# Cross-attention, then a routed expert layer, on one core: the seam between the two stages rearranged

## The chip, the cores and the metric

The kernel runs on one core of a Trainium2 chip. The metric is the device time of one execution in microseconds (us); lower is better. A profile shows one execution on five engines: PE (TensorE, with its weight loads as PEld), DVE (VectorE), ACT (ScalarE), POOL (GpSimd) and SP (SyncE, which only issues transfers here).

## What is computed

```python
# x: (8, 512, 512), ctx: (8, 120, 512), 8 experts of 512 x 512 x 512, all f32
def reference(x, ctx, Wk, Wq, Wv, bv, bq, Wo, bo, Wg, bg, W1, b1, W2, b2):
    k = ctx @ Wk.T;  v = ctx @ Wv.T + bv;  q = layernorm(x) @ Wq.T + bq
    x = x + (softmax(q @ k.T / sqrt(512)) @ v) @ Wo.T + bo
    n = layernorm(x)
    e = argmax(softmax(n @ Wg + bg))                  # one expert for each row
    h = gelu(n @ W1[e] + b1[e])                       # of that expert alone
    return x + h @ W2[e] + b2[e]
```

## The kernel before

**Preparation** (to about 113 us). The weights are folded so that the attention of a tile of 128 rows needs few products; on the way the weights of six of the eight experts are split into two 16-bit halves: `high(n)` on ACT (line 698) rounds 64 times the weight, `low(n)` on DVE (line 917) takes the rest. A pair is made for each of 64 weight chunks. They share their memory with the f32 weights, shifted by two chunks, so `high(n)` waits for `low(n-2)`.

**Attention** (about 113 to 224 us) works on 32 tiles of 128 rows, software-pipelined by hand. Each engine runs `step(k)`, and step k handles different tiles: PE transposes tile k, makes the scores of k-1, transposes the probabilities of k-2 and mixes the values of k-3 (lines 1417 to 1427). ACT copies the transposed tile k, normalises k+1, takes the exponentials of k-1 and the squares of k-4. DVE reads the scores of k-1 (`read_scores`), copies the probabilities of k-2 (`pT`), and finishes k-3 (`mixed`). Each engine executes in its written order. The first 8 steps are written out, 16 run in hardware loops, the last are written out again.

**Routing.** Four tiles are a group. For a group POOL computes gate logits (`scale`), DVE picks the expert of each row (`pick_experts`, at the end of step 4n+7), PE ranks the rows (`rank`, step 4n+8), DVE gives each its slot (`place`, step 4n+9), and POOL scatters the rows with indirect DMAs to a buffer in HBM that is ordered by expert (`route`, four DMAs of one tile each). So after attention the rows lie in 39 tiles that each belong to one expert. As the slots of the first groups never change, an early table is made from the first five groups (`early_counts`, `early_table` on DVE, in steps 26 and 27); it gives eight tiles whose rows are already there. The last two experts' weights are still to be split during attention: the 16 late chunks, `high` on POOL (line 605) ahead of the scatters, `low` on DVE. The rows of b1 and b2 are split likewise: four small loads on SP (line 440), a high part on POOL (line 618), and a low part on DVE in step 2 (line 1067).

**Experts** (from about 224 us). For tile j: SP loads the rows into one of 8 buffers; POOL normalises (`xhat`); ACT takes the high half (`x2_high`); DVE takes the rest (`x2_low`); SP transposes both with a DMA; PE multiplies by W1 (`up`, 12 products); ACT takes the gelu and its high half; DVE the rest (`g_low`); a second DMA transposes; PE multiplies by W2 (`down`); DVE adds the residual (`finish`); POOL scatters the result (`send`). The first 8 tiles get their biases from a product on PE; for the other 31 the eight rows of b1 and of b2 are spread over all partitions by 16 more products (`spread_bias`) which ACT copies out of two banks, and the late table, made on DVE once all groups are counted, says which expert a tile has.

**The seam.** PE runs `up_early(0)`, step 33 of attention, `up_early(1)`, step 34, `up_early(2)`, `down_early(0)`, step 36 (rank of the last group) and so on (lines 1515 to 1536). DVE runs `x2_low(0)`, step 33, `x2_low(1)`, `x2_low(2)`, ... (line 1156 on). `xhat` of tile 0 stands on POOL behind the scale of group 6 and behind all transposes of attention, as its one buffer is attention's.

## Time and profile before

| | us |
|---|---|
| median of 3 runs | 478.27 (476.48 to 482.96) |
| the profiled execution | 479.07 |
| its span, first to last instruction | 477.3 |
| PE busy in it | 418.4 (88%) |
| DVE, ACT, POOL busy | 254.6, 201.7, 193.0 |

PE's granted clock was 0.959 of full on average. Busy time overlaps between neighbours on one engine by about 0.1 us, so a pace is read from starts. The slices of the page show PE at nine tenths or more in most of the span, with a dip at about 120 us and another between 215 and 270 us.

### The profile page before, as it was taken

The page shows a single profiled execution, that of the slowest core. Times are in us where ns is not written, and L with a number is a line of the kernel's source. Part 1 is how long each engine was busy: PE and PEld are TensorE (multiplying, and loading weights), DVE is VectorE, ACT ScalarE, POOL GpSimd, SP SyncE. Part 2 cuts the span into 40 slices and gives each one's busy share as a digit, 9 for nine tenths or more (in the row PEclk, how much of TensorE's full clock was granted, in tenths as well). Part 3 has the DMA queues.
Part 4 walks back from the last instruction along what each step waited for, and adds up shares of the span by engine and source line. Part 5 has one row for each costly group of instructions (what it writes and reads, how often), then busy time and mean ns, then how long its engine had stood idle before and what let it go on. Part 6 is the DMA issues. An engine that isn't in the chain of part 4 may idle for free.

```text
span 477.3 us, 8257 instructions
## 1 busy us (share of the span) xinstructions
PE 418.4 (88%) x2083; PEld 224.1 (47%) x2084; DVE 254.6 (53%) x615; ACT 201.7 (42%) x411; POOL 193.0 (40%) x249
## 2 busy tenths in 40 slices
PE   6858999997599999986588799999989999999980
PEld 2355564565476667653133234444434444444430
DVE  0256899675347777896235434444545444544420
ACT  1242356646377777756052445233222332234210
POOL 8000001500116555655155224665556655566420
PEclk9979999999889999998789999999999999999986
DMA  7999975913434549533179778899998889989620
GB/s 248 335 326 384 383 294 187 384 49 115 156 88 147 204 137 331 166 121 116 44 199 204 178 157 171 198 186 191 200 193 184 190 217 176 208 166 210 128 46 0
DMA packets 116006, 90.91 MB, mean 190 GB/s; under 512 B 86630, under 2 KB 86642, under 8 KB 115976
## 3 DMA queue, kind: packets, MB, share of 16 engines
q1 hardware_dynamic: 108735, 70.55, 58.5%
q0 software_dynamic: 6400, 19.71, 11.7%
q10 hardware_dynamic: 840, 0.29, 0.4%
q8 instruction: 14, 0.23, 0.2%
q14 instruction: 17, 0.13, 0.1%
HBM read 50.37 MB, written 21.06 MB: 150 GB/s over the span
## 4 chain that ended last, share of the span: by engine, by line
PE 46%; SPq 16%; DMA 12%; DVE 10%; issue 7%; POOL 4%; ACT 2%; DVEq 0%; ACTq 0%; POOLq 0%
PE bank L1457 15%; PE bank L1460 7%; SPq L486 6%; DMA expert_weights<-in_x 5%; SPq L491 4%; PE bank L1364 4%; PE bank L1314 4%; PE bank L1292 3%; PE bank L1402 3%; DMA ey_bias_split_then_geluT<-work 3%; SPq L466 3%; PE bank L1384 2%; DMA key_bias_then_xn<-in_L_ffn_b 2%; PE bank L1274 1%; SPq L473 1%
## 5 line engine op out<-in xcount | busy, mean ns | idle before, releaser
L1457 PE MATMUL bank<-expert_weights 128*128 x312 | 77.1, 392 | 12.1 <-DMA expert_weights<-key_bias_then_xn 9.6
L1457 PE MATMUL bank<-expert_weights,ey_bias_split_then_geluT 128*128 x312 | 75.1, 384 | 4.0 <-DMA ey_bias_split_then_geluT<-work 3.9
L649 POOL DMA_INDIRECT out_x<-keys_values_then_rows_b x39 | 44.9, 1151 | 79.3 <-DVE keys_values_then_rows_b L1153 71.3
L825 ACT ACTIVATE work<-work 128x512 f32<-128x512 f32 x31 | 19.5, 630 | 109.6 <-DVE work L1208 109.6
L1153 DVE SCALAR_TENSOR_TENSOR keys_values_then_rows_b<-bank,keys_values_then_rows_b 128x512 f32<-128x512 f32 x39 | 27.0, 691 | 71.2 <-PE bank L1460 71.2
L1457 PEld LDWEIGHTS bank<-expert_weights 128*128 128x128 f16 x312 | 30.7, 100 | 52.1 <-issue 19.8
L1457 PEld LDWEIGHTS bank<-expert_weights,ey_bias_split_then_geluT 128*128 128x128 f16 x312 | 30.1, 98 | 43.0 <-issue 10.5
L637 POOL TENSOR_SCALAR work<-keys_values_then_rows_b 128x512 f32<-128x512 f32 x39 | 29.8, 765 | 32.9 <-DVE key_bias_then_xn L1141 31.3
L593 POOL DMA_INDIRECT routed_rows<-work,slot_index x32 | 32.8, 1024 | 23.0 <-DVE slot_index L1017 15.0
L923 DVE SCALAR_TENSOR_TENSOR expert_weights<-expert_weights 128x512 f16<-128x512 f32 (+1 forms) x64 | 41.2, 686 | 1.1 <-ACT expert_weights L702 0.7
L1460 PE MATMUL bank<-expert_weights,ey_bias_split_then_geluT 128*128 x156 | 40.5, 383 | 0.0
L702 ACT ACTIVATE expert_weights<-expert_weights 128x512 f16<-128x512 f32 x48 | 28.9, 628 | 27.3 <-DVE expert_weights L923 27.0
L643 POOL TENSOR_TENSOR keys_values_then_rows_b<-keys_values_then_rows_b 128x512 f32<-128x512 f32 x31 | 39.3, 1267 | 2.5 <-issue 2.4
L1460 PE MATMUL bank<-expert_weights 128*128 x156 | 40.1, 379 | 0.0
L1141 DVE TENSOR_TENSOR key_bias_then_xn<-work,key_bias_then_xn 128x512 f16<-128x512 f32 x39 | 26.7, 686 | 19.0 <-ACT key_bias_then_xn L815 19.0
L1402 PE MATMUL bank<-keys_values_then_rows_b,work 120*128 120x512 f32 (+1 forms) x64 | 36.3, 650 | 0.0
L890 DVE BATCH_NORM_STATS2 stats<-expert_weights 128x6 f32<-128x512 f32 x32 | 20.5, 682 | 29.3 <-DMA expert_weights<-in_x 29.2
L1208 DVE SCALAR_TENSOR_TENSOR work<-bank,work 128x512 f32<-128x512 f32 x31 | 21.4, 692 | 26.7 <-PE bank L1460 26.7
L1384 PE MATMUL bank<-keys_values_then_rows_b,work 128*128 128x128 f32 (+1 forms) x256 | 34.5, 279 | 0.0
L1384 PEld LDWEIGHTS bank<-keys_values_then_rows_b,work 128*128 128x128 f32 x256 | 31.9, 196 | 0.5 <-issue 0.5
L815 ACT ACTIVATE key_bias_then_xn<-work 128x512 f16<-128x512 f32 x39 | 24.0, 615 | 15.3 <-POOL work L637 15.3
L560 POOL TENSOR_SCALAR var_eps_x<-mean_var_x 128x32 f32<-128x32 f32 x1 | 0.7, 704 | 70.1 <-DVE mean_var_x L893 70.1
(184 smaller groups left out, 658.9 us busy)
## 6 DMA issues: line engine op xcount, KB each, us to landing
expert_weights<-in_L_ffn_W SPq DMA_DIRECT2D x14, 1024.0 KB, 10.1
keys_values_then_rows_b<-routed_rows SPq DMA_DIRECT2D x39, 258.0 KB, 3.0
expert_weights<-in_x SPq DMA_DIRECT2D x16, 512.0 KB, 9.1
expert_weights<-in_x SPq DMA_DIRECT2D x24, 256.0 KB, 2.7
routed_rows<-keys_values_then_rows_b POOLq DMA_DIRECT2D x9, 258.0 KB, 10.2
keys_values_then_rows_b<-in_x SPq DMA_DIRECT2D x8, 256.0 KB, 5.0
expert_weights<-in_L_ffn_W SPq DMA_DIRECT2D x8, 256.0 KB, 3.2
work<-in_ctx SPq DMA_DIRECT2D x1, 1920.0 KB, 22.9
```

Source lines behind the costliest of these rows:

```text
L486: sp.dma_start_transpose(x2T[t.half], xn2_split[t.half]).then_inc(x2T_in[t.half], 16)
L593: pool.indirect_dma_start(routed, bass.IndirectOffsetOnAxis(ap=slot_i[:, j:j + 1], axis=0), rows[:, j, :], None).then_inc(sent[j], 16)
L637: nc.gpsimd.tensor_scalar(xn2, rrow[t.buf][:, 0:D], rrow[t.buf][:, D:D + 1], rrow[t.buf][:, D + 1:D + 2], ALU.add, ALU.mult).then_inc(xn2_ ...
L643: nc.gpsimd.tensor_tensor(rrow[t.buf][:, 0:D], rrow[t.buf][:, 0:D], kv[:, bass.ds(ex + b2_at, D)], ALU.add).then_inc(res_ready, 1)
L649: pool.indirect_dma_start(out_rows, ids_of, rrow[t.buf][:, 0:D], None, bounds_check=T - 1, oob_is_err=False).then_inc(out_sent[t.buf], 16)
L702: nc.scalar.activation(w_split[:, bass.ds(n * 2 * D, D)], wall[:, bass.ds((n + GAP) * D, D)], ACT.Copy, scale=WSCALE).then_inc(high_done, 1)
L923: nc.vector.scalar_tensor_tensor(w_split[:, bass.ds(n * 2 * D + D, D)], wall[:, bass.ds((n + GAP) * D, D)], WSCALE, w_split[:, bass.ds(n * ...
L1153: nc.vector.scalar_tensor_tensor(rrow[t.buf][:, 0:D], bank[DOWN_BANK[t.half]][:, :], 1.0 / WSCALE, rrow[t.buf][:, 0:D], ALU.mult, ALU.add) ...
L1384: mm(bank[2 + j % 2][:, 0:P], xnT[j % 2][:, c, :], kv[:, bass.ds(b * (2 * D) + c * P, P)], start=(c == 0), stop=False)
L1402: mm(bank[6 + j % 2][:, :], probT[j % 2], kv[0:K, bass.ds(b * (2 * D) + D, D)], start=True, stop=True)\
L1457: mm(o, a[:, c, :], w_split[:, bass.ds(first + (2 * c + h) * D, D)], start=(c == 0 and h == 0 and not begun), stop=False)
L1460: last = mm(o, a[:, C + c, :], w_split[:, bass.ds(first + 2 * c * D, D)], start=False, stop=(c == C - 1))
```

## The change

- The early table is made from four groups (16 tiles), in steps 23 and 27 (`early_counts`, `early_table`), not from five.
- All 32 attention steps are written out; no engine loops in attention.
- The 16 late `high` parts move from POOL to ACT, one behind each of 16 steps (`HIGH_AT`); the `low` parts go where `LOW_AT` says.
- `pick_experts` moves from the end of step 4n+7 to step 4n+8, behind `read_scores`.
- The small bias loads are issued ahead of the second half of the x tiles; their low part on DVE moves from step 2 to step 6.
- `xhat` of tiles 0 to 3 writes to two buffers that are free earlier (`xn2_early`); POOL runs it for tiles 0 and 1 around the scatter of group 5, for 2 and 3 around that of group 6.
- At the seam DVE and ACT run step 32 behind the halves of tile 0 and step 33 behind those of tile 1; PE ranks group 6 behind `up_early(0)`.
- The 16 `spread_bias` products take three banks and stand behind tiles 5, 6 and 7 (6, 6, 4), not four behind each of 4 to 7.

```diff
-NEARLY_GROUPS = 5
+NEARLY_GROUPS = 4
...
+SPREAD_BANK = (4, 5, 7)
+SPREADS = {5: (3, 3), 6: (3, 3), 7: (2, 2)}
+HIGH_AT = {8: (48,), 9: (49,), 12: (50,), 13: (51,), 16: (52,), 17: (53,), 18: (54,), 20: (55,), 21: (56,), 23: (57,),
+           24: (58,), 25: (59,), 27: (60,), 28: (61,), 29: (62,), 30: (63,)}
+LOW_AT = {10: (48, 49), 14: (50, 51), 18: (52, 53), 19: (54,), 22: (55, 56), 24: (57,), 25: (58,), 26: (59,), 28: (60,),
+          29: (61,), 30: (62,), 31: (63,)}
...
# SP
                     sp.wait_ge(pre_dve, copies("dve"))
+                    sp.wait_ge(bias_parts, 2)
+                    for row in (0, LO_ROW):
+                        for m, b in enumerate((b1, b2)):
+                            sp.dma_start(b_stage[row:row + E, D * m:D * (m + 1)], b).then_inc(b_in, 16)
                 load_x(u, u)
             load_expert(E - 2, w_late)
-            sp.wait_ge(bias_parts, 2)
-            for row in (0, LO_ROW):
...
# POOL
-            highs_by_group = (2, 2, 2, 2, 4, 4)
...
             def xhat(t):
                 wait_apart(pool, row_in[t.buf], 16 * t.turn + 16, pool_waits)
-
-                wait_apart(pool, x2l_done, t.j, pool_waits)
...
+                if isinstance(t.j, int) and t.j <= C:
+
+                    need(pool, x2l_done, t.j - 1 if t.j < C else 0)
+                    if t.j == C:
+                        pool.wait_ge(tx_done, NT)
+                else:
+                    wait_apart(pool, x2l_done, t.j, pool_waits)
...
+            for g in range(2 * NTURN):
+                scale(seq, g, g % 2)
+                if g >= 2:
+                    renumber(seq, g // 2 - 1, g % 2)
+                if g == 2 * NTURN - 3:
+                    xhat(Slot(0))
+                elif g == 2 * NTURN - 2:
+                    step(Slot(0))
+                elif g == 2 * NTURN - 1:
+                    step(Slot(2))
+                route(g, g % 2)
+                if g == 2 * NTURN - 3:
+                    xhat(Slot(1))
+                elif g == 2 * NTURN - 2:
+                    step(Slot(1))
...
# ACT
-            with act.Fori(1, NTURN - 1) as i:
...
+            for k in range(-1, NT):
                 step(k, k % U, k // U)
+                for n in HIGH_AT.get(k, ()):
...
+                    high(n)
...
+            x2_high(Slot(0))
+            step(NT, 0, NTURN)
             nc.scalar.activation(gelu_warm[:, :], half[:, 0:1], ACT.Gelu)
-            x2_high(Slot(0))
+            x2_high(Slot(1))
             step(NT + 1, 1, NTURN)
-            x2_high(Slot(1))
...
# DVE, step
                     read_scores(k - 1, (j - 1) % U)
+                if j % G == 0 and is_tile(k - 8):
+                    pick_experts(c, 2 * turn + (j - 8) // G, (j - 8) // G % 2)
                 if is_tile(k - 2):
...
-                if j % G == G - 1 and is_tile(k - 7):
-                    pick_experts(c, 2 * turn + (j - 7) // G, (j - 7) // G % 2)
...
+            for k in range(NT):
                 step(c, k, k % U, k // U)
...
+                for n in LOW_AT.get(k, ()):
+                    low(n)
+                if k == 6:
+
+                    dve.wait_ge(b_high, 2)
...
             x2_low(Slot(0))
+            step(c, NT, 0, NTURN)
+            x2_low(Slot(1))
             step(c, NT + 1, 1, NTURN)
-            x2_low(Slot(1))
             x2_low(Slot(2))
...
# PE
+            for k in range(NT + 1):
                 step(k, k % U, k // U)
...
             up_early(0, first4)
+            rank(2 * NTURN - 2, 0)
             step(NT + 1, 1, NTURN)
...
+                for _ in range(SPREADS.get(n, (0, 0))[0]):
+                    spread_bias(next(spreads))
                 down_early(n - LAG, first4 if n - LAG < C else last4)
```

## Rows read from the trace of the kernel before

**Rows 1.** Busy time (and instructions) by engine in four stretches.

```profile
core 0: us, PE busy (x) PEld busy (x) DVE busy (x) ACT busy (x) POOL busy (x), PEclk, DMA share, GB/s
113.20:142.40 29.20, 21.14 (x129) 15.79 (x129) 10.93 (x37) 16.56 (x39) 3.04 (x6) 0.88 0.44 140
142.40:216.60 74.20, 70.68 (x470) 49.09 (x469) 59.97 (x226) 53.05 (x137) 44.13 (x71) 1.00 0.56 185
216.60:269.90 53.30, 37.55 (x164) 16.60 (x165) 25.33 (x73) 19.14 (x42) 22.53 (x33) 0.87 0.57 144
269.90:460.00 190.10, 185.88 (x848) 81.54 (x847) 85.73 (x133) 66.09 (x113) 103.34 (x98) 1.00 0.85 180
```

**Rows 2.** Chain that ended last, 112 to 135 us: start, length, what.

```profile
117.86 7.74 DMA key_bias_then_xn<-in_L_ffn_b
...
125.78 1.04 POOL b_b_split L618
...
126.90 1.05 POOL b_b_split L618
```

**Rows 3.** Timeline of PE: transposes of tiles 4, 6, 7, 8, 24, 31.

```profile
123.18 0.60 PE L1377 MATMUL bank<-identity,work 128*128 128x128 f32 x4
...
136.63 0.60 PE L1377 MATMUL bank<-identity,work 128*128 128x128 f32 x4
...
139.51 0.60 PE L1377 MATMUL bank<-identity,work 128*128 128x128 f32 x4
...
142.40 0.60 PE L1377 MATMUL bank<-identity,work 128*128 128x128 f32 x4
...
191.68 0.65 PE L1377 MATMUL bank<-identity,work 128*128 128x128 f32 x4
...
216.57 0.66 PE L1377 MATMUL bank<-identity,work 128*128 128x128 f32 x4 [0.30 <-ACT work L762]
```

**Rows 4.** Waits of ACT, 136 to 217 us: total, times, longest.

```profile
ACT work L777 <- DVE neg_row_max L1026: 20.0, 19, 2.8
```

**Rows 5.** Timeline of ACT: a pair of high parts; one attention step.

```profile
106.69 1.23 ACT L702 ACTIVATE expert_weights<-expert_weights 128x512 f16<-128x512 f32 x2 [1.36 <-DVE expert_weights L923]
...
146.04 0.36 ACT L777 ACTIVATE work<-bank,neg_row_max 128x120 f32<-128x120 f32 x1 [1.63 <-DVE neg_row_max L1026]
...
147.57 0.81 ACT L762 ACTIVATE work<-expert_weights,neg_mean_rstd_x,rstd_x 128x512 f32<-128x512 f32 x1
```

**Rows 6.** Timeline of DVE around the seam.

```profile
209.75 0.17 DVE L1121 TENSOR_SCALAR early_tile_experts<-early_table_scratch 128x8 int32<-128x8 f32 x1
...
219.93 0.74 DVE L1046 SCALAR_TENSOR_TENSOR work<-bank,row_sum_inverses,keys_values_then_rows_b 128x512 f32<-128x512 f32 x1
...
226.31 0.69 DVE L1141 TENSOR_TENSOR key_bias_then_xn<-work,key_bias_then_xn 128x512 f16<-128x512 f32 x1 [2.07 <-ACT key_bias_then_xn L815]
...
236.92 0.68 DVE L1141 TENSOR_TENSOR key_bias_then_xn<-work,key_bias_then_xn 128x512 f16<-128x512 f32 x1
...
258.82 0.17 DVE L1175 SCALAR_TENSOR_TENSOR tiles_int<-bank,expert_base_rows 128x8 int32<-128x8 f32 x1 [4.41 <-PE bank L1527]
...
264.28 0.68 DVE L1141 TENSOR_TENSOR key_bias_then_xn<-work,key_bias_then_xn 128x512 f16<-128x512 f32 x1
```

**Rows 7.** Timeline of SP: issue of the first three row loads.

```profile
212.34 3.48 SPq L473 DMA_DIRECT2D keys_values_then_rows_b<-routed_rows  x3
```

**Rows 8.** Timeline of PE at the seam: first products of tiles 0, 1, 2, 5.

```profile
230.33 3.59 PE L1457 MATMUL bank<-expert_weights 128*128 x8 [5.07 <-DMA expert_weights<-key_bias_then_xn]
...
240.88 3.47 PE L1457 MATMUL bank<-expert_weights 128*128 x8 [4.55 <-DMA expert_weights<-key_bias_then_xn]
...
246.55 1.90 PE L1457 MATMUL bank<-expert_weights 128*128 x8
...
268.86 1.09 PE L1448 MATMUL bank<-b_b_split,expert_rows_one_hot 40*128 40x512 f16 x3 [2.44 <-ACT keys_values_then_rows_b L835]
269.88 1.90 PE L1457 MATMUL bank<-expert_weights 128*128 x8
```

**Rows 9.** Page, groups of instructions: scatter of a tile; low parts.

```profile
L593 POOL DMA_INDIRECT routed_rows<-work,slot_index x32 | 32.8, 1024 | 23.0 <-DVE slot_index L1017 15.0 <-issue 7.2 <-POOL work L601 0.6
L923 DVE SCALAR_TENSOR_TENSOR expert_weights<-expert_weights 128x512 f16<-128x512 f32 (+1 forms) x64 | 41.2, 686 | 1.1 <-ACT expert_weights L702 0.7
```

More of the change, by code:

```diff
@@ L844, in step_of @@
                     x2_high(t + 2)
-                if isinstance(t.j, int) and NE - 4 <= t.j < NE:
-                    if t.j == NE - 4:
+                if isinstance(t.j, int) and t.j in SPREADS:
+                    first = sum(sum(SPREADS[k]) for k in SPREADS if k < t.j)
+                    if first == 0:
                         act.wait_ge(tabled, 3)
@@ L1425, in step @@
                     mix(k - 3, (j - 3) % U, 2 * turn + (j - 3) // G)
[L1426 removed]
+                if j % G == 0 and is_tile(k - 8) and k != NT:
                     rank(2 * turn + (j - 8) // G, (j - 8) // G % 2)
[L1429 to L1434 removed]
+            for k in range(NT + 1):
                 step(k, k % U, k // U)
[L1436 removed]
+                if k == G * NEARLY_GROUPS + 6:
                     pe.wait_ge(early_seen, 1)
```

129 lines of the change are left out of this document (32 added, 97 removed).

## The prediction

> **What bounds the kernel now.** I read the page's slices first: PE is near nine tenths nearly everywhere, so only its dips can give much. The busy time by stretch places them [rows 1]. From 269.9 us on PE is busy 185.9 of 190.1 us: that stage is 39 tiles of products and the change adds nothing to it. Of the 53.3 us from tile 31's transposes to tile 5's first products PE is busy 37.6, at a granted clock of 0.87, and of the 29.2 us at the start of attention 21.1. Attention between them is busy 70.7 of 74.2 us, but there busy time hides waits, so I go by the starts of the transposes, one of which opens each step.
>
> The chain of waits shows the first dip [rows 2]: the small bias loads land 7.74 us after their issue, POOL splits them in 1.04 + 1.05 us, and DVE, in step 2, waits for that. ACT's exponentials and so PE stand still behind it. The steps of tiles 4 and 6 lie 13.45 us apart; the next two steps take 2.88 and 2.89 us [rows 3].
>
> In attention, tiles 8 to 24 come every 3.08 us (49.28 us for 16) and tiles 24 to 31 every 3.56 us (24.89 for 7) [rows 3], against 2.88 where nothing waits. ACT waits 20.0 us in 19 places for the row maxima from DVE [rows 4]: DVE reads them late, because at the end of every fourth step it sits in `pick_experts` waiting for POOL, and at the end also makes the early table.
>
> At the seam PE waits 5.07 us for tile 0's transposed rows and 4.55 us for tile 1's, and after either its eight first products take 3.59 and 3.47 us, where those of tile 2 take 1.90 [rows 8]: half the clock, 1.2 for 2.4 GHz.
>
> **The change part by part.** The sum is made against the profiled execution, 479.07 us (span 477.3 and 1.7 around it); it lies 0.8 us above the median, 0.2%, which I neglect.
>
> *Bias loads and the split on DVE.* Without the wait steps 4 to 6 would take 2 x 2.88 = 5.77 us, not 13.45: 7.7 us are gained, the slow clock after the stop included [rows 3]. The cover: DVE asks for the parts in step 6, which then begins at about 123.18 + 5.77 = 128.95 and ends some 3 us later. Even if the loads land no earlier than before, POOL is through at 126.90 + 1.05 = 127.95 [rows 2]. DVE's own 1.2 us in step 6 has slack in a ramp; if not it costs 1.2. The x tiles 4 to 7 are issued four transfers later, about 1.4 us, and ACT needs the first of them some 6 us after its issue. Take 7.7; bounds 6.5 and 7.7.
>
> *Attention.* Taken off: POOL's 16 high parts, two or four of which stand ahead of each scatter; DVE's stop in `pick_experts` ahead of the next row maxima; the table's steps on DVE, which now lie four steps apart instead of one. Added: ACT's 16 high parts at 0.6 us [rows 5], 9.6 us. ACT's saturated step is 2.34 us (146.04 to 147.57 + 0.81 [rows 5]), so over tiles 8 to 30 it needs 2.34 + 9.6 / 23 = 2.76 us a tile: below PE's 2.88, but with little slack. DVE makes the same 16 low parts of 0.69 us [rows 9], in other places; its busy 60.0 of 74.2 us [rows 1] fits too. Writing the loops out is costed at nothing: the last steps are written out already and are the slowest of all [rows 3]. What is new is that ACT now waits in order for low parts: `high(54)` in step 18 needs `low(52)` of the end of DVE's step 18. And PE's `rank` still waits once in four steps for the pick, which starts late in the step. So I don't take the floor. I expect 3.10 us a tile throughout, what the first 16 show, since the table's excess is what the change spreads out: 23 x 3.10 = 71.3 against 74.2 us. Gain 2.9. Bounds: at PE's own 2.88 plus about 0.3 us in six ranks, 68.0, gain 6.2; with all of ACT's 9.6 us exposed on the 71.3, loss 6.7.
>
> *The seam.* Before, `x2_low(0)` starts at 226.31, behind the gelu table on ACT, behind `xhat(0)` on POOL, behind the scale of group 6 [rows 6]. After, all that lies earlier, and it starts behind DVE's step 31: that tile's last sum ends at 219.93 + 0.74 = 220.67 [rows 6], a low part follows, so 221.3. From its start to PE's first product take 230.33 - 226.31 = 4.0 us as before. Gain 5.0. This needs `xhat(0)` in time. The early table is done at 209.92 in step 27 [rows 6] and row 0 is issued at 212.34 [rows 7]; by step counts this is the same place after, some 10 us ahead of the need, and its row load, normalising and half take about 5. Covered; if the table slips by a whole step it still fits.
>
> *The clock.* PE now waits at most some 2 us ahead of tile 0. Before tile 5 it waited 2.44 us and ran at full clock behind it, 1.90 us [rows 8]. So tiles 0 and 1 run at full clock: (3.59 - 1.90) + (3.47 - 1.90) = 3.3 us.
>
> *The second wait.* `x2_low(1)` stood at 236.92 [rows 6], behind step 33 on DVE, which waits for a mix that PE does behind tile 0's product. Now it stands ahead of step 33. What is late next is POOL: it holds the scatter of group 5 (four of 1.02 us plus a gap of 0.3, 5.3 us [rows 9]) until row 0 has come, so the scale of group 6 starts about 2.5 us later than before, and DVE's pick of that group, which now stands ahead of `x2_low(1)`, waits for it. I work out 10.3 us after tile 31's transposes for `x2_low(1)`, 14.3 for PE, and PE is through with tile 0 and step 33 at about 13: of the 4.55 us some 1.2 stay. Gain 3.3; it is nothing if POOL is 3.3 us later still, and 4.5 if on time.
>
> *The spread products.* From the late table's first step, 258.82, to tile 5, 269.88, there are 11.06 us [rows 6, 8]. `x2_low(5)` started at 264.28; with 4.0 us to PE, 268.3 was possible, but PE first waited 2.44 us for ACT's copies between the spread products. These now stand behind tile 5: 1.6 gained, and four more products of 0.25 us remain to be done later, 1.0. Gain 0.6. The seam in sum: 5.0 + 3.3 + 3.3 + 0.6 = 12.2.
>
> *Sum.* 7.7 + 2.9 + 12.2 = 22.8; 479.07 - 22.8 = 456.3, forecast 456.
>
> On the clock, a stop of 4.55 us was followed by the low level and one of 2.44 us was not [rows 8]. The Trainium skill, "TensorE: Matmul & The Clock Gate", Part 1, says that the gate's look at activity runs free of the kernel, so that where the change of level falls varies between runs. By that rule a stop of 1 to 2 us among light work, as it remains here, could still cost the level, and the sum would be 456 by the row and 459 to 460 by the rule.
>
> **The rivals.** *(A) ACT becomes the bound.* For it: 2.76 against 2.88 us a tile, with chained waits. Against: ACT idles 20 us in attention now [rows 4]. If the 9.6 us are all exposed: 466.
>
> *(B) The seam keeps a part of its waits.* The clock falls again (3.3) and POOL, with a scatter held for row 0, is 4 us late: 463. For it: the order on POOL is tight. Against: the early row has several us of slack.
>
> *(C) The seam's gain is given back.* The expert stage would have to be set by something that doesn't start earlier, its transfers for instance (DMA share 0.85 [rows 1]). Against: PE is busy 185.9 of 190.1 us there. Only the first two terms stay: 456 + 12.2 = 468.
>
> *(D) Slower: high and low parts lock step.* ACT waits in order for a low part, DVE in order for the maxima and a high part; if each of the 16 costs a whole step of 2.88 us, 46 us, the time is 502. It decides from 2.0 us a part on, (22.8 + 9.6) / 16, for slower by over 2%. Against: nearly every `HIGH_AT` stands a step or more behind the low part that it needs.
>
> **How the numbers follow.** Forecast 0.62 (its own range 451 to 461: terms at 6.5 to 7.7, 0 to 6.2, 11 to 13.4, minus up to 0.8 for the profile's offset), A 0.14, B 0.12, C 0.08, D 0.04. The range from 449 to 467 holds the forecast, A and B, and leaves out C and D and some of the tails. Two per cent, about what a measurement of this kernel can tell from no change, puts the border at 468.7: forecast 0.62, A 0.12, B 0.11 and C 0.03 lie below; 0.08 within; D and worse, 0.04, slower.
>
> **What would show it.** After the change: no stop at tile 4 and steps of 2.9 us there (first term); 70 to 73 us from tile 8 to tile 31 (second; A if ACT is then busy without a gap); `up_early(0)` some 8 us after tile 31's transposes and eight products in 1.9 us for tiles 0 and 1, tile 1 with a wait near 1 us (seam; B if not); tile 5's products some 41 us after tile 31's transposes, not 53; and from there to the end the same length but for 1 us (C if longer). The prediction is wrong if ACT waits for DVE's low parts in most of the 16 steps, or if the first tile's rows come after attention ends.

## The result and the profile after

The changed kernel takes 466.68 us (median, 462.08 to 468.99), the kernel before in the same series 479.42 (475.60 to 483.07). The ratio is 0.9733, 95% interval 0.9677 to 0.9789: faster by 12.7 us where 22.8 were forecast. The ratios compare fast executions alone, so a ratio need not be the quotient of the two medians shown. The profiled execution took 465.99 us, its span is 464.3 for 477.3. Line numbers below are those of the changed kernel; an experiment that adds lines shifts them.

The busy time by stretch, bounded as in [rows 1]:

```profile
core 0: us, PE busy (x) PEld busy (x) DVE busy (x) ACT busy (x) POOL busy (x), PEclk, DMA share, GB/s
114.97:136.49 21.52, 18.89 (x129) 14.20 (x130) 10.79 (x36) 16.69 (x38) 2.98 (x6) 1.00 0.57 190
136.49:211.03 74.54, 70.08 (x469) 50.41 (x469) 55.96 (x226) 62.70 (x153) 34.34 (x55) 0.98 0.55 182
211.03:254.17 43.14, 35.30 (x161) 15.93 (x159) 23.89 (x71) 17.79 (x39) 22.53 (x32) 0.92 0.65 173
254.17:444.27 190.10, 182.71 (x833) 80.37 (x834) 85.83 (x132) 66.68 (x116) 102.45 (x97) 1.00 0.88 182
```

The start of attention is 7.7 us shorter at full clock, the seam 10.2 us. Attention between them, 74.54 us for 74.17, has gained nothing, and its clock, 1.00 before, is 0.98. The last stage does the same work in 210.1 us to the end of the span, for 207.5.

The timeline of PE in the changed kernel: the transposes of tiles 4, 8, 19, 20 and 24, the scores in the last of these steps (L1360), then the rank (L1386), transposes and scores at tile 25, the transposes of 26 and 28, the rank and transposes at 29, those of 31, and the seam.

```profile
124.94 0.60 PE L1353 MATMUL bank<-identity,work 128*128 128x128 f32 x4
...
136.49 0.60 PE L1353 MATMUL bank<-identity,work 128*128 128x128 f32 x4
...
169.71 0.60 PE L1353 MATMUL bank<-identity,work 128*128 128x128 f32 x4
...
174.07 0.66 PE L1353 MATMUL bank<-identity,work 128*128 128x128 f32 x4 [1.32 <-ACT work L759]
...
186.23 0.60 PE L1353 MATMUL bank<-identity,work 128*128 128x128 f32 x4
186.67 1.06 PE L1360 MATMUL bank<-keys_values_then_rows_b,work 128*128 128x128 f32 x8
...
190.79 0.21 PE L1386 MATMUL bank<-expert_one_hot,strictly_before 128*128 128x32 f16 x1 [1.51 <-DVE expert_one_hot L1000]
...
190.95 1.09 PE L1353 MATMUL bank<-identity,work 128*128 128x128 f32 x4
191.83 1.92 PE L1360 MATMUL bank<-keys_values_then_rows_b,work 128*128 128x128 f32 x8
...
195.29 0.60 PE L1353 MATMUL bank<-identity,work 128*128 128x128 f32 x4
...
201.05 0.60 PE L1353 MATMUL bank<-identity,work 128*128 128x128 f32 x4
...
205.09 0.19 PE L1386 MATMUL bank<-expert_one_hot,strictly_before 128*128 128x32 f16 x1 [0.99 <-DVE expert_one_hot L1000]
...
205.23 0.63 PE L1353 MATMUL bank<-identity,work 128*128 128x128 f32 x4
...
211.03 0.60 PE L1353 MATMUL bank<-identity,work 128*128 128x128 f32 x4
...
218.34 0.60 PE L1419 MATMUL bank<-b_b_split,expert_rows_one_hot 40*128 40x512 f16 x1 [1.82 <-issue]
220.37 3.59 PE L1428 MATMUL bank<-expert_weights 128*128 x8 [1.42 <-DMA expert_weights<-key_bias_then_xn]
...
226.93 1.90 PE L1428 MATMUL bank<-expert_weights 128*128 x8
...
231.92 1.90 PE L1428 MATMUL bank<-expert_weights 128*128 x8 [0.83 <-DMA expert_weights<-key_bias_then_xn]
...
254.17 1.90 PE L1428 MATMUL bank<-expert_weights 128*128 x8 [1.46 <-DMA expert_weights<-key_bias_then_xn]
```

Tiles 8 to 19 come every 3.02 us (33.22 / 11; before 33.92). Then come four long steps: 4.36 us to tile 20, 4.72 to tile 25, 4.34 to tile 26, 4.18 to tile 29. The third is the clock: behind the stop of 1.51 us, from 190.95 to 193.90 us, it is granted at 0.50, the lower level, and the scores take 1.92 us, where they take 1.06 at the full level. The other three are stops, and the timelines of ACT (first fence) and DVE (second) show what PE waited for.

```profile
171.50 0.63 ACT L699 ACTIVATE expert_weights<-expert_weights 128x512 f16<-128x512 f32 x1 [1.33 <-DVE expert_weights L921]
```

```profile
170.78 1.28 DVE L921 SCALAR_TENSOR_TENSOR expert_weights<-expert_weights 128x512 f16<-128x512 f32 x2
...
187.31 0.16 DVE L1070 TENSOR_TENSOR tiles_int<-bank,expert_base_rows 128x8 int32<-128x8 f32 x1
...
189.13 0.17 DVE L1078 SCALAR_TENSOR_TENSOR last_tile_rows<-last_tile_rows,expert_base_rows 128x8 f32<-128x8 f32 x1
189.33 0.23 DVE L1022 TENSOR_SCALAR gate_and_mean_from_x<-bank,std_x 128x8 f32<-128x8 f32 x1
...
189.66 0.17 DVE L996 TENSOR_REDUCE gate_max<-gate_logits_biased 128x4 f32<-128x32 f32 x1
...
190.54 0.19 DVE L1000 TENSOR_TENSOR expert_one_hot<-first_pick_rank,gate_max 128x32 f16<-128x32 f32 x1
...
216.35 0.68 DVE L1117 TENSOR_TENSOR key_bias_then_xn<-keys_values_then_rows_b,key_bias_then_xn 128x512 f16<-128x512 f32 x1
...
221.07 0.68 DVE L1117 TENSOR_TENSOR key_bias_then_xn<-keys_values_then_rows_b,key_bias_then_xn 128x512 f16<-128x512 f32 x1
```

At tile 20, ACT's `high(54)` waits for `low(52)`, the first of the two at 170.78, and ACT's next transposed tile stands behind it. At tile 25, the ten small operations of `early_counts` (187.31 to 189.30) push the scores and then the pick back, and PE's rank waits for the pick. At tile 29 the early table does the same. The waits in attention, from tile 8 to 31 (total, times, longest; ACT's rows are the first fence, PE's the second):

```profile
ACT work L774 <- DVE neg_row_max L1024: 7.3, 13, 1.6
...
ACT expert_weights L699 <- DVE expert_weights L921: 1.3, 1, 1.3
```

```profile
PE bank L1386 <- DVE expert_one_hot L1000: 3.1, 6, 1.5
PE bank L1353 <- ACT work L759: 1.3, 1, 1.3
```

ACT's waits for the row maxima, 18.9 us from tile 8 to 31 in the kernel before (20.0 in the longer window of [rows 4]), are down to 7.3; the 9.6 us of high parts fill what is gained, and PE is no faster for it.

### The profile page after: what moved, and what is told of

Read it like the earlier page. It is cut to its first block, busy times and chain, and to the rows that moved or that the text cites. A ratio compares the mean times of both kernels' runs of the same rounds, so it can differ in the third digit from the quotient of the medians.

```text
span 464.3 us, 8003 instructions
## 1 busy us (share of the span) xinstructions
PE 413.4 (89%) x2083; PEld 223.3 (48%) x2084; DVE 250.6 (54%) x615; ACT 211.9 (46%) x427; POOL 183.2 (39%) x233
## 4 chain that ended last, share of the span: by engine, by line
PE 62%; DMA 17%; DVE 6%; SPq 6%; issue 4%; ACT 2%; POOL 0%; POOLq 0%; DVEq 0%; ACTq 0%
PE bank L1428 20%; PE bank L1431 10%; DMA ey_bias_split_then_geluT<-work 6%; DMA work<-in_ctx 5%; PE bank L1360 5%; PE bank L1340 4%; PE bank L1378 4%; PE bank L1290 4%; PE bank L1268 3%; DMA out_x<-keys_values_then_rows_b 3%; PE bank L1353 3%; SPq L496 2%; PE bank L1250 2%; DMA expert_weights<-key_bias_then_xn 1%; PE bank L1419 1%
## 5 line engine op out<-in xcount | busy, mean ns | idle before, releaser
L1428 PE MATMUL bank<-expert_weights,ey_bias_split_then_geluT 128*128 x312 | 73.8, 379 | 8.3 <-DMA ey_bias_split_then_geluT<-work 8.3
L699 ACT ACTIVATE expert_weights<-expert_weights 128x512 f16<-128x512 f32 x64 | 38.8, 626 | 28.7 <-DVE expert_weights L921 28.4
L921 DVE SCALAR_TENSOR_TENSOR expert_weights<-expert_weights 128x512 f16<-128x512 f32 x64 | 42.4, 698 | 1.1 <-ACT expert_weights L699 0.6
L1431 PE MATMUL bank<-expert_weights,ey_bias_split_then_geluT 128*128 x156 | 40.0, 379 | 0.0
L1378 PE MATMUL bank<-keys_values_then_rows_b,work 120*128 120x512 f32 x64 | 35.3, 634 | 0.0
L1360 PE MATMUL bank<-keys_values_then_rows_b,work 128*128 128x128 f32 x256 | 34.7, 280 | 0.0
L631 POOL TENSOR_SCALAR work<-keys_values_then_rows_b 128x512 f32<-128x512 f32 x35 | 26.6, 761 | 18.4 <-DVE key_bias_then_xn L1117 13.7
L1360 PEld LDWEIGHTS bank<-keys_values_then_rows_b,work 128*128 128x128 f32 x256 | 32.0, 196 | 0.5 <-issue 0.5
L1117 DVE TENSOR_TENSOR key_bias_then_xn<-work,key_bias_then_xn 128x512 f16<-128x512 f32 x35 | 24.0, 686 | 13.3 <-ACT key_bias_then_xn L813 13.3
L1122 DVE TENSOR_TENSOR work<-work 128x512 f16<-128x512 f32 x39 | 27.2, 698 | 0.5 <-ACT work L828 0.5
```

Of the source, the lines that this page charges most:

```text
L631: nc.gpsimd.tensor_scalar(xn2_of(t), rrow[t.buf][:, 0:D], rrow[t.buf][:, D:D + 1], rrow[t.buf][:, D + 1:D + 2], ALU.add, ALU.mult).then_in ...
L699: nc.scalar.activation(w_split[:, bass.ds(n * 2 * D, D)], wall[:, bass.ds((n + GAP) * D, D)], ACT.Copy, scale=WSCALE).then_inc(high_done, 1)
L921: nc.vector.scalar_tensor_tensor(w_split[:, bass.ds(n * 2 * D + D, D)], wall[:, bass.ds((n + GAP) * D, D)], WSCALE, w_split[:, bass.ds(n * ...
L1122: nc.vector.tensor_tensor(gel_split[t.half][:, D:2 * D], hid, gel_split[t.half][:, 0:D], ALU.subtract).then_inc(gl_done, 1)
L1360: mm(bank[2 + j % 2][:, 0:P], xnT[j % 2][:, c, :], kv[:, bass.ds(b * (2 * D) + c * P, P)], start=(c == 0), stop=False)
L1378: mm(bank[6 + j % 2][:, :], probT[j % 2], kv[0:K, bass.ds(b * (2 * D) + D, D)], start=True, stop=True)\
```

## The experiments

Theory: attention gained nothing because of three in-order stops (at tiles 20, 25 and 29) and the clock that falls behind them; the seam gained by its order. Rivals: ACT's load is what counts in attention (rival A of the prediction); at the seam the clock, POOL's order or the transfers count. Each kernel was timed beside the kernel before on the same chip. The stretches are differences of starts in one profiled execution each: T8, T19, T31 are the transposes of tiles 8, 19, 31; "tile 0", "tile 5" are their first products, counted from T31.

| kernel | median us | ratio to before (95%) | T8-T19 | T19-T31 | tile 0 | tile 5 | tile 5 to end |
|---|---|---|---|---|---|---|---|
| before | 479.4 to 481.5 | | 33.92 | 40.25 | 13.76 | 53.31 | 207.45 |
| changed, first profile | 466.68 | 0.9733 (0.9677 to 0.9789) | 33.22 | 41.32 | 9.34 | 43.14 | 210.13 |
| after_again | 465.62 | 0.9667 (0.9637 to 0.9697) | 33.24 | 43.80 | 9.15 | 42.40 | 210.14 |
| split_only | 472.63 | 0.9825 (0.9792 to 0.9858) | 34.01 | 40.20 | 13.78 | 52.66 | 207.27 |
| high54 | 462.59 | 0.9615 (0.9579 to 0.9650) | 33.22 | 39.68 | 8.79 | 41.94 | 207.30 |
| warm | 462.78 | 0.9630 (0.9587 to 0.9673) | 33.23 | 39.87 | 9.16 | 42.39 | 206.54 |
| level | 461.67 | 0.9636 (0.9588 to 0.9683) | 33.23 | 36.75 | 8.59 | 41.72 | 210.22 |
| no_late_split | 460.81 | 0.9601 (0.9543 to 0.9659) | 33.23 | 38.34 | 8.55 | 41.45 | 209.39 |
| route_first | 463.47 | 0.9682 (0.9629 to 0.9735) | 33.23 | 42.71 | 8.64 | 42.10 | 208.21 |
| seam_old_order | 478.96 | 0.9973 (0.9933 to 1.0012) | 33.22 | 39.94 | 13.64 | 55.44 | 209.46 |
| seam_old_all | 476.53 | 0.9961 (0.9915 to 1.0008) | 33.23 | 41.42 | 13.89 | 54.45 | 210.28 |
| high_pool | 466.79 | 0.9783 (0.9717 to 0.9849) | 33.96 | 43.53 | 9.24 | 42.45 | 206.49 |
| level_pick_old | 459.58 | 0.9619 (0.9550 to 0.9689) | 33.06 | 36.87 | 8.65 | 42.71 | 209.88 |
| level2 | 461.66 | 0.9625 (0.9545 to 0.9704) | 33.23 | 37.18 | 8.64 | 41.75 | 212.21 |

**split_only.** The kernel before, with one line moved and one wait on POOL.

```diff
-                if k == 2:
+                if k == 6:
                     dve.wait_ge(b_high, 2)
```

> The kernel before with one part of the change: DVE makes the low part of the small biases in step 6 of attention, not in step 2 (POOL waits for its own high parts ahead of its first scale, as the changed kernel does). The order of the loads and all else stay. My theory: the split and its stop are a matter of this one wait, so the transposes of tiles 4 and 8 lie 11.5 us apart, as in the changed kernel, not 19.2, and the time falls by the first term, 7.7 us: ratio 0.984. Rival: the order of the loads is what does it (the bias parts issued earlier), then the stop only moves to step 6 and the ratio is 0.995 to 1.0. Rival: the gain is given back before the seam, whose rows come from a later place: T4 to T8 shorter by 7.7 us, the time within 2 us of before.

T4 to T8 takes 11.55 us, as in the changed kernel, and the ratio is 0.9825, 8.4 us of 480. So the one wait was the whole of the first dip; the order of the loads, which stayed, plays no part in it.

**after_again.** The changed kernel, unchanged.

> The changed kernel once more, unchanged, for the spread of its stretches between two executions. If the four long attention steps (tiles 19 to 20, 24 to 25, 25 to 26 and 28 to 29, 4.2 to 4.7 us each) come from the written order, they are there again at the same tiles, within 0.3 us; if they are chance, elsewhere. The low level of the clock at tile 0's first products (3.59 us for eight): there again, if the stops ahead of it set it; if it depends on where the clock's look falls, 1.9 us in some executions. The start of attention (115.91 us) and the last stage (210.1 us): if transfers' timing alone made them 1.8 and 1.7 us longer than my sum, they move by as much again.

The steps to tiles 20, 25 and 29 are long again, by the same amounts (4.36, 4.75, 4.17). The clock falls again behind the stop at tile 25 and longer, so that the next two steps take 5.25 and 3.76. Another wait is new: step 22 (to tile 23) takes 3.56 us, because ACT's `high(56)` waits 1.15 us for the last expert's weights. Tile 0 has the low level again (3.54 us for its eight products). The preparation ended 0.67 us earlier than in the first profile; the last stage took the same 210.1.

**high54.**

```diff
-HIGH_AT = {8: (48,), 9: (49,), 12: (50,), 13: (51,), 16: (52,), 17: (53,), 18: (54,), 20: (55,), 21: (56,), 23: (57,),
+HIGH_AT = {8: (48,), 9: (49,), 12: (50,), 13: (51,), 16: (52,), 17: (53,), 19: (54,), 20: (55,), 21: (56,), 23: (57,),
...
-LOW_AT = {10: (48, 49), 14: (50, 51), 18: (52, 53), 19: (54,), 22: (55, 56), 24: (57,), 25: (58,), 26: (59,), 28: (60,),
+LOW_AT = {10: (48, 49), 14: (50, 51), 18: (52, 53), 20: (54,), 22: (55, 56), 24: (57,), 25: (58,), 26: (59,), 28: (60,),
```

> The changed kernel with one entry of HIGH_AT moved: high(54) in ACT's step 19, not 18, and low(54) in DVE's step 20, not 19. My theory: in step 18 ACT stood in order behind low(52) of DVE's step 18, and that made the step from tile 19 to tile 20 4.36 us; moved, it is 2.9 to 3.1, and tile 8 to tile 31 takes 73.1 us for 74.5; ratio to before lower by 0.003. Rival, ACT's load bounds attention: a moved high part costs the same in the next step, and the 33 steps from 8 to 31 keep their sum, 74.5 us within 0.3.

T19 to T20 is 2.89 us, so the stop was the written order; T8 to T31 is 72.90. What is late next: with the stop gone ACT comes to `high(56)` in step 21 before the last expert's first chunk has landed, and step 22 takes 4.16 us. ACT's timeline, then PE's, in this run:

```profile
179.82 0.63 ACT L699 ACTIVATE expert_weights<-expert_weights 128x512 f16<-128x512 f32 x1 [1.34 <-DMA expert_weights<-in_L_ffn_W]
```

```profile
181.69 0.66 PE L1353 MATMUL bank<-identity,work 128*128 128x128 f32 x4 [1.11 <-ACT work L759]
```

Against the first profile the stop's 1.5 us and 1.4 us of the clock, which did not fall in this execution (tile 25 to 26 takes 2.92 us, for 4.34), are gained, and 1.2 of it is given back in step 22.

**no_late_split.** No late pairs: the kernel leaves out the split of the last two experts' weights, and PE waits for their loads instead, so it serves only to price the pairs.

```diff
+HIGH_AT = {}
+LOW_AT = {}
...
-                nc.vector.tensor_scalar(early_ex[:, :], tv_e[:, 0, :], float(E - 1), 1.0, ALU.min,
+                nc.vector.tensor_scalar(early_ex[:, :], tv_e[:, 0, :], float(E - 3), 1.0, ALU.min,
```

> The changed kernel without the 16 late pairs of high and low parts; the last two experts' weights are loaded but not split, and their rows are multiplied with expert 5's weights instead. It prices ACT's load. If ACT's 9.6 us were exposed (the prediction's rival A), tile 8 to tile 31 falls from 74.5 to PE's floor, 67 to 68 us. My theory: only the stop of step 19 (1.4 us) and DVE's low parts around steps 22 to 26 go, while the early counts and table still stand ahead of the pick: 71 to 73 us, long steps still at 24 and 28.

T8 to T31 takes 71.57 us. Without a single late pair on ACT or DVE attention is 3.0 us shorter than in the first profile and 1.5 shorter than in warm, which has the same attention as the changed kernel and no fall of the clock (73.10); PE's floor isn't reached, and the steps to tiles 25 and 29 are still long (4.69, 4.17). Nearly all of the 1.5 us against warm is the step to tile 20 (2.89 for 4.36). So ACT's load is not the bound, and rival A falls.

**level.** Other places for the pairs, for `early_counts` (first condition) and for `early_table` (second).

```diff
+HIGH_AT = {8: (48,), 9: (49,), 11: (50,), 12: (51,), 13: (52,), 15: (53,), 16: (54,), 17: (55,), 22: (56,), 23: (57,),
+           24: (58,), 25: (59,), 27: (60,), 28: (61,), 29: (62,), 30: (63,)}
+LOW_AT = {10: (48, 49), 11: (50,), 14: (51, 52), 16: (53,), 18: (54, 55), 23: (56,), 24: (57,), 25: (58,), 27: (59,),
+          28: (60,), 29: (61,), 30: (62,), 31: (63,)}
-                if k == G * NEARLY_GROUPS + 7:
+                if k == G * NEARLY_GROUPS + 6:
-                if k == G * NEARLY_GROUPS + 11:
+                if k == G * NEARLY_GROUPS + 10:
```

> The changed kernel with other places in attention: each high part stands at least two steps behind the low part that it needs or one step behind it where DVE has nothing else to do; the first chunk of the last expert stands in step 22, not 21; DVE makes the early counts in step 22 and the early table in step 26, in steps whose successor has no rank, not in 23 and 27. My theory: the long steps at tiles 19, 24, 25 and 28 are in-order stops, so all go and tile 8 to tile 31 takes 70 to 71 us (3.05 a tile) for 74.5; the ratio falls to 0.958 to 0.962 with it. Rival, ACT's load: the same 16 parts on the same engine, 74 to 75 us. Rival, the table's cost only moves: tile 8 to 31 takes 73, with the long steps now at 22 to 23 and 26 to 27.

T8 to T31 takes 69.98 us, with the same 16 parts on the same engine: 3.04 a tile. Only the step to tile 25 is still longer than 3.6 us (3.88; PE's rank waits 0.66 there). So what was taken off the stops at tiles 20, 25 and 29 is worth 73.10 - 69.98 = 3.1 us, and the falls of the clock come on top. In whole executions these 3.1 us don't show: the ratio, 0.9636, fell less than I had expected (0.958 to 0.962), and its interval overlaps those of warm and high54.

**level2 and level_pick_old.** The first moves the last low parts by a step (24 to 31, none in 23). The second is level with DVE's pick of groups 0 to 5 put back to the end of step 4n+7.

```diff
-                if j % G == 0 and is_tile(k - 8):
+                if j % G == 0 and is_tile(k - 8) and k >= NT:
...
+                if j % G == G - 1 and is_tile(k - 7) and k < NT - 1:
+                    pick_experts(c, 2 * turn + (j - 7) // G, (j - 7) // G % 2)
```

> The levelled attention with one remaining long step (tile 24 to 25, 3.88 us) taken up: no low part in DVE's step 23, which follows the early counts; the last expert's low parts stand one a step in steps 24 to 31, its high parts in 22, 23 and 25 to 30. My theory: the rank of step 24 finds its pick in time, that step is 3.4 us, and tile 8 to 31 takes 69.4 to 69.7 us; the time is that of the levelled run or up to 1 us less. Rival: the low part that now stands ahead of the early table in step 26 delays the maxima of step 27, a long step there, 70.5 to 71.5 us.

> The run with the levelled attention (tile 8 to 31 in 69.98 us) with one part of the change undone: DVE picks the expert of a group at the end of step 4n+7 again, ahead of the next row maxima, not behind them in step 4n+8 (group 6 and 7 stay). My theory: the pick ahead of the maxima costs what the first eleven tiles show between the kernel before and the changed one, 0.7 us in 11 tiles, so 70.7 to 72 us. Rival: what counted there was POOL's high parts, which are gone in both, and the pick's place is worth nothing or, since the rank no longer waits for it (0.66 us at tile 24), the old place is better: 69 to 70 us.

In level2 the step to tile 25 is short, but now that to tile 29 is 3.64 us and T8 to T31 takes 70.41, just under the rival's 70.5 to 71.5: as it said, the long step moved to the table, and nothing was gained. With the pick at its old place T8 to T31 takes 69.93 us without one step over 3.6. The moved pick gives attention nothing once POOL's high parts and the stops are gone; my 0.7 us for it fell. At 459.58 us this is the fastest of all; its interval overlaps those of level, level2, high54 and warm, so which of these is best stays open.

**high_pool.** The 16 high parts back on POOL, the low parts in their old steps.

```diff
+            highs_by_group = (2, 2, 2, 2, 4, 4, 0, 0)
             for g in range(2 * NTURN):
                 scale(seq, g, g % 2)
+                for _ in range(highs_by_group[g]):
+                    high(n_high)
+                    n_high += 1
```

> The changed kernel with the 16 late high parts on POOL again, two or four ahead of each scatter, and DVE's 16 low parts in the steps in which they stood before; table, pick, bias split and seam as changed. My theory: what the move to ACT gives is small, tile 8 to tile 19 takes 33.9 us (as before the change) for 33.2, the step of tile 19 is short again, and tile 19 to 31 takes 39 to 41; the time stays within 3 us of the changed kernel, unless tile 0's normalising, which then stands behind group 5's four high parts on POOL, comes late: then tile 0's first products stand 11 us or more behind tile 31's transposes, for 9.2. Rival: the ACT move is what the change lives on in attention, 77 us or more from tile 8 to 31.

T8 to T19 takes 33.96 us, as before the change, so the move to ACT, with the places of the low parts, is worth 0.7 us there. T19 to T31 takes 43.53, more than the 39 to 41 that I expected: ranks wait 2.27 and 1.65 us at tiles 25 and 29, and the clock is low for two steps behind the first. From T8 on that is 77.49 us, past the 77 that the rival named. A part of it is seen on DVE: the early counts take 2.84 us (187.54 to 190.38), where they take 2.02 in the changed kernel. One of their small operations on DVE, then the pair of high parts on POOL:

```profile
188.01 0.55 DVE L1089 CAST tiles_cumulated<-tiles_int 128x8 f32<-128x8 int32 x1
```

```profile
187.91 1.21 POOL L666 TENSOR_SCALAR expert_weights<-expert_weights 128x512 f16<-128x512 f32 x2
```

The same cast takes 0.17 us in the changed kernel, where POOL has no such pair. So beside the table the move to ACT is worth more than 0.7 us; how much, without the clock, was not separated. The time is that of the changed kernel, and the seam is the same (42.45), so POOL's load is not what holds tile 0.

**seam_old_order and seam_old_all.** Old order on DVE and, in the same way, on ACT. The last two edits, PE's rank of group 6 ahead of tile 0's products as before, are in the second kernel alone.

```diff
-            x2_low(Slot(0))
             step(c, NT, 0, NTURN)
-            x2_low(Slot(1))
+            x2_low(Slot(0))
             step(c, NT + 1, 1, NTURN)
+            x2_low(Slot(1))
             x2_low(Slot(2))
...
-                if j % G == 0 and is_tile(k - 8) and k != NT:
+                if j % G == 0 and is_tile(k - 8):
...
             up_early(0, first4)
-            rank(2 * NTURN - 2, 0)
```

> The changed kernel with the old order at the seam on DVE and ACT: steps 32 and 33 ahead of the halves of tile 0 and of tile 1, as before the change; POOL and PE as changed. It prices the order alone. My theory: tile 0's low part stands behind DVE's pick of group 6, which waits for POOL's scale, so it starts 9.5 to 10.5 us behind tile 31's transposes, for 5.2, and tile 5's products come 3 to 5 us later, 46 to 48 us. Rival: POOL's early normalising alone brought the gain and the order matters little: 43 to 44 us. Rival: the old order deprives the first two tiles of the clock too, 49 us or more.

> The changed kernel with the whole old order at the seam: steps 32 and 33 ahead of the halves of tiles 0 and 1 on DVE and ACT, and PE's rank of group 6 ahead of tile 0's products again, not behind them; POOL, the table and the spread products as changed. The last run, which left the rank behind tile 0's products, had DVE's place step wait 8.66 us for it. My theory: order and rank belong together; with both old tile 1's first products come 20 to 22 us behind tile 31's transposes, not 25.4, and tile 5's 47 to 51, for 55.4 with the order alone and 42.4 to 43.1 as changed. Rival: the rank doesn't matter, 55 us again. Rival: POOL's earlier normalising is what gains and the order alone is worth nothing, 43 us.

Both lose the seam's whole gain: tile 0 is back at 13.6 to 13.9 us, tile 5 at 54 to 55 (53.31 before), the ratio at 0.996 to 0.997. I had expected 46 to 51 and kept some gain for POOL's early normalising, the earlier table and the spread products; they give none that shows without the order. The reverse, the new order without them, was not run. Both kernels keep the split's 7.7 us and are no faster than before for it: in seam_old_all's profile the preparation is 4.1 us later, the seam 1.1 and the last stage 2.8 us longer than before. But that execution took 479.91 us, more than the kernel's median; in seam_old_order's profile, the fastest of its executions (474.56), the preparation is not later, and the seam and the last stage are 2.1 and 2.0 us longer. So where a median execution loses the 7.7 us isn't shown. PE's timeline in seam_old_all:

```profile
222.27 0.21 PE L1386 MATMUL bank<-expert_one_hot,strictly_before 128*128 128x32 f16 x1 [3.30 <-DVE expert_one_hot L1000]
...
227.36 3.59 PE L1428 MATMUL bank<-expert_weights 128*128 x8 [2.61 <-DMA expert_weights<-key_bias_then_xn]
...
237.85 3.51 PE L1428 MATMUL bank<-expert_weights 128*128 x8 [4.48 <-DMA expert_weights<-key_bias_then_xn]
```

Both tiles wait, and both run at the low level, as in [rows 8]. The place of the rank alone may be worth 1.0 us (54.45 for 55.44), though two profiles of the changed kernel differ by 0.74 there.

**route_first.** POOL scatters group 5 ahead of normalising tile 0.

```diff
-                if g == 2 * NTURN - 3:
-                    xhat(Slot(0))
-                elif g == 2 * NTURN - 2:
+                if g == 2 * NTURN - 2:
                     step(Slot(0))
...
                 route(g, g % 2)
                 if g == 2 * NTURN - 3:
+                    xhat(Slot(0))
                     xhat(Slot(1))
```

> The changed kernel with one order on POOL altered: the scatter of group 5 ahead of tile 0's normalising, which waits for its row load, not behind it. My theory: the scale of group 6 and so DVE's pick, which stands ahead of tile 1's low part, come 2 to 2.5 us sooner (the pick ends 7 us behind tile 31's transposes, for 9.5), tile 0 stays; tile 1's first products follow tile 0's without a wait, and tile 5's stand 41 to 42.5 us behind tile 31's transposes, for 42.4 to 43.1. Rival: the scatter's transfers delay the row load, tile 0's first products come 1 us or more later than 9.3 us, and nothing is gained. Rival: the transposing transfers of tile 2 set the end of the seam, then tile 5 stays at 42.4 to 43.1 whatever POOL does.

The last operation of group 6's pick starts 7.97 us behind T31, for 8.67 and 9.54 in the two profiles of the changed kernel, but level, with POOL's order unchanged, has 6.78. Tile 2 waits 2.01 us for its transposing transfer, as the second rival has it; tile 5 comes at 42.10, inside the range of my theory and inside the 41.45 to 43.14 of the kernels with the seam as changed. A gain from this order isn't shown, and which account holds stays open.

**warm.** Products without use fill PE's stops ahead of tile 0.

```diff
+            for _ in range(14):
+                mm(bank[0][:, :], ones_h[:, :], w_split[:, 0:D], start=True, stop=True)
             pe.wait_ge(b_low, 1)
```

> The changed kernel with 14 products more on PE, of 512 columns each and without use, between attention's step 32 and tile 0's first products, where PE otherwise waits. If the low level of the clock at tile 0 follows from PE's stops ahead of it, its eight first products take 1.9 us, not 3.59, and tile 5's products come 1.5 to 2 us earlier behind tile 31's transposes (41.2 to 41.6 us for 43.14). If PE isn't the bound of the seam there (the rows of tile 1 or the mixes behind them come no earlier), the eight take 1.9 us and tile 5 still stands at 43 us. If the products only delay PE, tile 0 starts later than 9.3 us behind tile 31's transposes and the seam is longer than 43.14 us.

PE's timeline: the stop at tile 25, the products without use (L1414), and the first products of tiles 0, 1 and 2.

```profile
189.57 0.19 PE L1386 MATMUL bank<-expert_one_hot,strictly_before 128*128 128x32 f16 x1 [1.51 <-DVE expert_one_hot L1000]
...
189.71 0.63 PE L1353 MATMUL bank<-identity,work 128*128 128x128 f32 x4
...
213.70 3.19 PE L1414 MATMUL bank<-expert_weights,ones_f 128*128 128x512 f16 x14
...
217.53 1.90 PE L1431 MATMUL bank<-expert_weights 128*128 x8 [0.32 <-DMA expert_weights<-key_bias_then_xn]
...
223.19 1.90 PE L1431 MATMUL bank<-expert_weights 128*128 x8 [1.22 <-DMA expert_weights<-key_bias_then_xn]
...
229.64 1.90 PE L1431 MATMUL bank<-expert_weights 128*128 x8 [2.29 <-DMA expert_weights<-key_bias_then_xn]
```

The eight products take 1.90 us, not 3.59, and tile 1 comes 14.82 us behind T31, for 15.15 in after_again and 15.90 in the first profile. But tiles 1 and 2 wait, 1.22 and 2.29 us, and tile 5 stands at 42.39, for 42.40 in after_again. In level, where tile 0's eight products take 3.55 us, tile 1 comes at 14.60 and tile 5 at 41.72. What tile 5 follows is the late table: in the ten profiles with the new order at the seam its products start 9.08 to 9.23 us behind the table's first step on DVE, which comes 33.27 us behind T31 in warm and 33.32 in after_again.

Tile 2's transfer was issued at 223.28 and its products begin 6.36 us later, where tile 0's came 3.26 us behind the issue. SP's issues of the two transfers and of a row load ahead of the second, then POOL's first and last scatter of group 6:

```profile
214.27 1.36 SPq L496 DMA_TRANSPOSE expert_weights<-key_bias_then_xn  x1
...
222.56 0.35 SPq L483 DMA_DIRECT2D keys_values_then_rows_b<-routed_rows  x1
223.28 1.44 SPq L496 DMA_TRANSPOSE expert_weights<-key_bias_then_xn  x1
```

```profile
221.15 1.08 POOL L603 DMA_INDIRECT routed_rows<-work,slot_index  x1 [3.00 <-DVE slot_index L1015]
...
225.09 0.96 POOL L603 DMA_INDIRECT routed_rows<-work,slot_index  x1 [0.30 <-issue]
```

The late transfer falls together with those four scatters, but they don't explain it: in eight other profiles (changed, after_again, high54, level, no_late_split, high_pool, level_pick_old, level2) the first scatter also starts 2.13 or 2.14 us ahead of the issue, and tile 2's products begin 3.6 us behind it. What differs in warm is the row load, issued 0.72 us ahead of the transfer and not 2.4 to 4.0. In route_first it is 3.4 us ahead and the products still begin 4.81 us behind the issue; so the cause stays open.

## Why the prediction was right and wrong

The sum gave 456.3 us, the profiled execution took 465.99. The measured median, 466.68 us, lies 0.3 us inside the range that was drawn to hold rivals A and B; as A isn't what happened and B only in part, that the range holds is luck. The 9.7 us lie in four places: attention 74.54 for 71.3 (3.2), the seam 43.14 for the 40.1 that its terms make, 53.31 - 12.2 less the 1.0 moved behind tile 5 (3.0), the preparation (1.8) and the last stage (2.7 longer, 1.0 of it forecast: 1.7).

**Bias split: right.** 7.67 us from tile 4 to 8, forecast 7.7; alone, 8.4 us of the whole.

**Attention: the step that failed.** I took "3.10 us a tile throughout, what the first 16 show, since the table's excess is what the change spreads out". The first eleven tiles are at 3.02. The last twelve take 41.32 us, not the 37.2 of that pace. Spreading the table did not take it off the path: both of its parts were put in the step ahead of a pick that PE's rank needs at once, where I had spoken only of a pick "which starts late in the step". And I named `high(54)` behind `low(52)` as the new wait but put no price on it; it cost 1.5 us. With those places mended, 69.98 us: below my 71.3, so the gain was there to be had. Rival A, which I held likelier than B, is refuted by no_late_split and level; that the time came near its 466 is chance. Rival D didn't come: of the 16 high parts on ACT one waited for a low part, 1.3 us. Writing the loops out cost nothing that shows: in high_pool, with them written out, tiles 8 to 19 take 33.96 us, for 33.92.

**The clock: failed, and not priced in attention at all.** I wrote that "tiles 0 and 1 run at full clock". Tile 1 does, so its half of the 3.3 us came. Tile 0's eight products took 3.59 and 3.54 us (granted clock 0.50 in the first), behind stops of 1.82 and 1.42 us (1.62 and 1.65) with one short product between them, more in sum than the "some 2 us" that I went by; and they took 2.58 to 3.59 us in all nine profiles with the new order and PE's stops unfilled. One row, a stop of 2.44 us that cost no level, was too little to go by. In attention, behind the stop of 1.51 us at tile 25 or that of 1.31 or 1.32 us at tile 20, the level fell in four of six profiles of this same attention order (the two of the changed kernel, route_first, seam_old_all), not in warm and seam_old_order, at 1.4 to 3.2 us a fall. Behind tile 25's stop alone, 1.50 to 1.53 us in eight profiles (with high54 and no_late_split), it fell in three. So one execution can't price a stop; the part of its cost that is the clock is a chance. The Trainium skill, "TensorE: Matmul & The Clock Gate", Part 1, has the gate's look at activity run free of the kernel, so that the point of a change varies between runs. The six profiles, in which the same stop ends in either level, agree with that. The sum by the rule, 459 to 460, lies nearer to 465.99, but not for its reason, as the level at tile 0 doesn't set tile 5.

Tile 0's half, 1.7 us, would also have been worth less than its price, since `x2_low(1)` sets tile 1 anyway: with the level kept (warm) tile 1 waits 1.22 us and gains 0.33 us on after_again, and tile 5 gains none.

**The order at the seam: right in kind and nearly in size.** `x2_low(0)` starts 5.3 us behind tile 31's transposes, forecast 4.7, and PE follows 4.0 us later as priced; `x2_low(1)` at 10.0, forecast 10.3. Undone (seam_old_all) tile 5 comes 11.3 to 12.1 us later. Rival B came true in part: the clock fell at tile 0, but `x2_low(1)` came at 10.0 us (10.9 in after_again), not 4 us late, and the seam lies 3.0 us over the sum, not B's 7.3. The remaining error at tile 1, 15.90 for 14.3, is the late start (0.6) and the clock of tile 0; from tile 1 to tile 5 it is 27.24 us for the 25.8 forecast. PE waits there for the transposing transfers of tiles 2 and 5 (0.83 and 1.46), but the step that I had wrong lies ahead of tile 5's: the late table. Its first step on DVE, in the first profile:

```profile
244.94 0.17 DVE L1151 SCALAR_TENSOR_TENSOR tiles_int<-bank,expert_base_rows 128x8 int32<-128x8 f32 x1 [4.21 <-PE bank L1499]
```

From it to tile 5 it is 9.23 us, for the 9.5 of my price (11.06 less 1.6), so the term of the spread products held. But it comes 33.9 us behind tile 31's transposes, where the sum, at 40.1 for tile 5, asks for 30.6: I added gains up along tiles 0 and 1 and did not follow the chain of the last group's rank and table.

**Preparation and last stage.** Twelve profiles with the changed kernel's preparation begin attention at 114.15 to 118.24 us, mean 115.5; the kernel before and split_only at 114.14 and 115.12. The 1.8 us of the first profile lie within that spread. The last stage takes 206.5 to 212.2 us in the same twelve, mean 209.2, for 207.4 in the other two: 1.8 longer where 1.0 was priced for the moved products. Whether the 0.8 is a cost or spread stays open. Rival C, the whole gain of the seam given back, didn't come; whether its mechanism takes a part of it was not tried.

## What to carry to other kernels

Where engines run in a written order, a moved piece of work is priced by the step that follows it: who needs the next result of this engine at once, and how many steps lie between a part and the part that it waits for. Balanced busy time says little; here the same parts on the same engines and the same table, placed a step or two apart, were worth 3.1 us of attention, and in the three profiles with them so placed the clock did not fall there. At a seam, undo one ingredient at a time: without the order on two engines the others gave nothing that shows. And time that PE saves ahead of a tile is worth little where another chain, here the late table's, sets its start.

## What the runs showed of the hardware

A stop of PE of 1.3 to 1.5 us can be followed by the low clock level for one or two steps, in some executions and not in others, as told above. And small DVE operations, here two with two inputs from SBUF, stretch while POOL computes. The timeline of DVE in the kernel before, in the pick of a group, and of POOL beside it:

```profile
168.62 0.37 DVE L999 TENSOR_TENSOR gate_scratch<-gate_logits_biased,gate_max 128x32 f32<-128x32 f32 x1
169.03 0.55 DVE L1000 TENSOR_TENSOR gate_scratch<-gate_scratch,first_pick_rank 128x32 f32<-128x32 f32 x1
169.61 0.19 DVE L1001 TENSOR_REDUCE gate_max<-gate_scratch 128x4 f32<-128x32 f32 x1
```

```profile
168.33 1.21 POOL L612 TENSOR_SCALAR expert_weights<-expert_weights 128x512 f16<-128x512 f32 x2
```

The same two operations take 0.19 us each in the changed kernel, where POOL has no high parts. The second ends at 169.58, as POOL's pair does at 169.54. A cast with one input stretched as well, 0.55 us for 0.17 (high_pool). The Trainium skill, "SBUF — State Buffer", section "SBUF: two separate sides", tells of one pair of ports that DVE and POOL hold in turn for whole instructions; the rows of the two agree, at 0.2 to 0.4 us an operation. How much of the 0.7 us by which the parts on POOL lengthen tiles 8 to 19 (high_pool) is this, and how much their place ahead of the scatters, was not measured.
